# First stage: residual add and statistics ahead of VectorE's ternary weight steps, third attention's key product behind the up-products

**Trace summary.** How to read it: one execution, slowest core, us unless ns; L and a number is a source line. 1 busy time by engine, 2 the same in 40 slices (tenths; PEclk the granted TensorE clock), 3 DMA queues, 4 the chain that set the end, 5 groups by cost and what they waited for, 6 DMA issues and landing times.

```text
span 362.6 us, 5654 instructions; the slowest of 8 cores (355.0 to 362.6 us)
## 1 busy us (share of the span) xinstructions
PE 301.8 (83%) x2100; PEld 180.5 (50%) x2102; DVE 212.9 (59%) x491; ACT 197.5 (54%) x417; POOL 127.2 (35%) x133
## 2 busy tenths in 40 slices
PE   2886697679799997989887886999977598899993
PEld 2553264534234343446644644789854486434441
DVE  2699844446477676654548862333334665459982
ACT  2220325536598880366519976778833695226552
POOL 3425454260000001056224943444512292306562
PEclk9996699899899998999579998999998755689998
DMA  8992000060345630000000000000000000000000
GB/s 153 319 319 113 0 0 3 0 232 0 118 127 220 231 116 2 0 3 2 3 0 0 2 1 2 0 2 0 3 3 0 2 2 2 0 2 0 0 4 29
DMA packets 3363, 18.24 MB, mean 50 GB/s; under 512 B 639, under 2 KB 895, under 8 KB 1799
## 3 DMA queue, kind: packets, MB, share of 16 engines
q1 hardware_dynamic: 3191, 17.63, 15.2%
q10 hardware_dynamic: 144, 0.25, 0.2%
HBM read 17.61 MB, written 0.26 MB: 49 GB/s over the span
## 4 chain that ended last, share of the span: by engine, by line
PE 53%; DVE 19%; ACT 14%; issue 6%; POOL 4%; DMA 2%; POOLq 0%; SPq 0%; ACTq 0%; DVEq 0%
PE PS L1745 6%; PE PS L1369 5%; PE PS L1373 5%; PE PS L1375 5%; PE PS L1374 5%; ACT MA L790 3%; DMA ROW<-in_rows 2%; DVE MA L1102 2%; PE PS L1737 2%; POOL MA L468 2%; PE PS L1739 2%; PE PS L1738 2%; PE PS L1857 2%; PE PS L1602 1%; PE PS L1636 1%
## 5 line engine op out<-in xcount | busy, mean ns | idle before, releaser
L402 POOL TENSOR_TENSOR ARS<-AVE,EXPO 128x4 f32<-128x4 f32 x8 | 8.1, 1016 | 83.2 <-DVE AVE L883 83.2
L498 POOL TENSOR_TENSOR MA<-MA 120x1024 f16<-120x1024 f32 x12 | 25.4, 2127 | 28.4 <-ACT MA L694 28.3
L1745 PE MATMUL PS<-MA,W 128*128 128x512 f32 x64 | 33.1, 607 | 0.0
L1369 PE MATMUL PS<-SELX 128*128 128x512 f16 x86 | 28.0, 472 | 1.3 <-ACT SET L644 1.3
L717 ACT ACTIVATE MA<-PS,B1P 128x512 f32<-128x512 f32 x32 | 21.9, 686 | 12.4 <-PE PS L1745 8.0
L546 POOL TENSOR_TENSOR MA<-MA 128x512 f16<-128x512 f32 x16 | 18.5, 1158 | 24.6 <-ACT MA L846 24.6
L1102 DVE TENSOR_REDUCE MA<-PS 128x4 f32<-128x480 f32 x32 | 19.5, 652 | 11.0 <-PE PS L1602 10.9
L557 ACT ACTIVATE ANT<-PS 128x256 f32<-128x256 f32 (+2 forms) x15 | 6.4, 426 | 33.1 <-PE PS L1559 15.1
L557 ACT ACTIVATE MA<-PS 128x512 f32<-128x512 f32 (+3 forms) x37 | 16.2, 456 | 13.8 <-PE PS L1585 7.4
L688 ACT ACTIVATE MA<-PS 120x1024 f32<-120x1024 f32 x16 | 16.4, 1025 | 6.3 <-PE PS L1636 6.0
L1239 DVE SCALAR_TENSOR_TENSOR MA<-PS,BUS,MA 128x256 f32<-128x256 f32 x16 | 7.7, 484 | 19.4 <-ACT MA L767 19.4
(11 more groups left out here) (382 smaller groups left out, 905.8 us busy)
## 6 DMA issues: line engine op xcount, KB each, us to landing
AA<-in_split SPq DMA_DIRECT2D x9, 1024.0 KB, 4.9
W<-in_w SPq DMA_DIRECT2D x2, 2048.0 KB, 19.7
MA<-in_mid SPq DMA_DIRECT2D x1, 1216.0 KB, 13.0
SELX<-in_select SPq DMA_DIRECT2D x1, 512.0 KB, 16.9
ROW<-in_rows SPq DMA_DIRECT2D x1, 449.0 KB, 8.5
EAR<-in_early SPq DMA_DIRECT2D x1, 384.0 KB, 5.7
X<-in_x SPq DMA_DIRECT2D x1, 256.0 KB, 3.6
LAT<-in_late SPq DMA_DIRECT2D x1, 256.0 KB, 16.7
```

The costliest lines, as they stand in the source:

```text
L498: pool.tensor_tensor(ETL[u % 3][0:S2], ET[u % 2][0:S2], ETH[u % 3][0:S2], ALU.subtract).then_inc(sem["at_etl"], 1)
L1369: mm(bank(k), SELX[:, SEL_QH, 0, :], SELX[:, SEL_QH, :, :], start=True, stop=True)
L1745: mm(bank((4, 0)[(e - 1) % 2]), W2[:, e - 1, c, :], HID[:, c, :], start=(c == 0), stop=(c == 3)).then_inc(sem["m1_dn_ps"], 1)
```

**Timings so far.**

| what | value |
|---|---|
| median of 3 runs | 365.14 us (364.93 to 366.2) |
| profiled execution, its own time | 364.45 us |
| its span, slowest core (core 6) | 362.6 us |
| spans of the 8 cores, 0 to 7 | 359.8, 357.5, 362.0, 359.3, 355.0, 360.8, 362.6, 357.2 us |
| mean granted TensorE clock of the cores | 0.894 (core 6) to 0.925 (core 1) |
| busy in core 6's span: PE, DVE, ACT, POOL | 83%, 59%, 54%, 35% |

**Reference program.**

```python
# attention of layer 0: softmaxed q and k, kv product, then
out = q + einsum(q, kv) * D_inv
x = x + (out @ Wp.T + bp)
# feed-forward of layer 0 on the layer-normed x
def _bitlinear(x, w_latent):
    scale = clip(mean(abs(w_latent), axis=1, keepdims=True), 1e-05, None)
    tern = clip(round(w_latent / scale), -1.0, 1.0)
    w = w_latent + (tern - w_latent)
    return x @ (w * scale).T
h = _bitlinear(x, w_fc) + gate * (x @ v.T @ fast_b.T @ u.T)
r = maximum(h, 0.0)
x = x + _bitlinear(r * r, w_proj)
# layer 3, much later: k = ctx @ Wk + bk, whose product is made early
```

**Patch.** VectorE: the residual add, the statistics and the norm move ahead of most of the weight steps. One step (`half` subtracted) stays before the add, one (`w` subtracted) stands between statistics and norm, and the other two, WFC and BDA, follow the norm. TensorE: the key product `k3` moves from before the transposes to behind the four up-products; two warm-up products (128x512 bf16, results unused) stand before the transposes and two behind them. ScalarE's eviction of `k3` and VectorE's low part of it move behind the ReLUs and behind the squares. `PREP` follows the new order on ScalarE.

```diff
 # VectorE
                 dve.tensor_tensor(OO[:, :, :], OO[:, :, :], QK[:, 0, :, :], ALU.add).then_inc(sem["a1_o"], 1)
                 step(dve.tensor_tensor(ABS[:, 0, :], ABS[:, 0, :], half, ALU.subtract))
-                step(dve.tensor_tensor(ABS[:, 0, :], ABS[:, 0, :], w, ALU.subtract))
-                step(dve.tensor_tensor(ABS[:, 0, :], ABS[:, 0, :], w, ALU.add))
-                step(dve.tensor_tensor(ABS[:, 0, :], ABS[:, 0, :], SCL[0], ALU.mult))
-                dve.wait_ge(*ready("low_ps"))
-                dve.scalar_tensor_tensor(WFC[:, :], bank(7), GATE, ABS[:, 0, :], ALU.mult, ALU.add).then_inc(by("wfc"), 1)
-                dve.wait_ge(*ready("bda_ps"))
-                dve.tensor_tensor(BDA[:, :], bank(4, 0, D), early("bd"), ALU.mult).then_inc(by("bda"), 1)
                 after("proj_ps")
                 after("xb")
                 dve.tensor_tensor(x[:, :, :], bank4(3), x[:, :, :], ALU.add).then_inc(sem["a1_x"], 1)
                 after("x", 1)
                 stats(v, "a1", 1, x)
+                step(dve.tensor_tensor(ABS[:, 0, :], ABS[:, 0, :], w, ALU.subtract))
                 norm(v, "a1", 1, x)
+                step(dve.tensor_tensor(ABS[:, 0, :], ABS[:, 0, :], w, ALU.add))
+                step(dve.tensor_tensor(ABS[:, 0, :], ABS[:, 0, :], SCL[0], ALU.mult))
+                dve.wait_ge(*ready("low_ps"))
+                dve.scalar_tensor_tensor(WFC[:, :], bank(7), GATE, ABS[:, 0, :], ALU.mult, ALU.add).then_inc(by("wfc"), 1)
+                dve.wait_ge(*ready("bda_ps"))
+                dve.tensor_tensor(BDA[:, :], bank(4, 0, D), early("bd"), ALU.mult).then_inc(by("bda"), 1)
...
-                dve.wait_ge(*ready("k3h"))
-                dve.scalar_tensor_tensor(KHL["a3"][:, 1, :], bank(7, 0, NB * S2), vec("bk3"), ...).then_inc(by("k3l"), 1)
                 for c in range(4):
                     after("relu", c + 1)
                     dve.scalar_tensor_tensor(R2[:, c, :], ...).then_inc(sem["a1_sq"], 1)
+                dve.wait_ge(*ready("k3h"))
+                dve.scalar_tensor_tensor(KHL["a3"][:, 1, :], bank(7, 0, NB * S2), vec("bk3"), ...).then_inc(by("k3l"), 1)
                 after("dn_ps")
 # ScalarE: "act.activation(KHL["a3"][:, 0, :], bank(7, ...), ACT.Identity, bias=vec("bk3"))" with its two waits
 # moves from before the "betar" eviction to behind the four ReLUs of the up-products
 # TensorE
                 beta_rows(1).then_inc(by("betar_ps"), 1)
-                pe.wait_ge(loaded["late"], 16)
-                pe.wait_ge(*ready("wfc"))
-                mm(bank(7, 0, NB * S2), late("k3"), CT[:, :, :], start=True, stop=True).then_inc(by("k3_ps"), 1)
+                warm_up(1, 2)
                 inc(turned(0, AN, "a1_xn", NB + 1), "xn_ps")
+                warm_up(1, 2)
                 after("xnt", 2)
                 pe.wait_ge(*ready("wfc"))
                 for c in range(4):
                     inc(mm(bank((1, 2, 3, 0)[c]), WFC[:, 128 * c:128 * c + 128], ANT[:, :, :], start=True, stop=True), "h_ps")
+                pe.wait_ge(loaded["late"], 16)
+                mm(bank(7, 0, NB * S2), late("k3"), CT[:, :, :], start=True, stop=True).then_inc(by("k3_ps"), 1)
```

More of the change, by code:

```diff
@@ L107 @@
     pool=("ones", "k2l", "va2", "va2", "betas", "wpj", "slot_rs", "slot_xn", "w1g", "va3", "va3", "w1g"),
-    scalar=("k2h", "fbv", "a8x", "abs", "a1w", "half", "o2", "k3h", "betar", "ke2", "ke2", "ke2", "ke2", "w1h", "ke3", "ke3", "ke3", "ke3", "set", "set",
+    scalar=("k2h", "fbv", "a8x", "abs", "a1w", "half", "o2", "betar", "k3h", "ke2", "ke2", "ke2", "ke2", "w1h", "ke3", "ke3", "ke3", "ke3", "set", "set",
             "w1h") + ("wh",) * PIECES,
@@ L595, in _ @@
             copy(ANT[:, :, :], bank4(2), "a1_ot")
-            act.wait_ge(loaded["keep"], 16)
-            act.wait_ge(*ready("k3_ps"))
-            act.activation(KHL["a3"][:, 0, :], bank(7, 0, NB * S2), ACT.Identity, bias=vec("bk3")).then_inc(by("k3h"), 1)
             act.wait_ge(*ready("betar_ps"))
@@ L609, in _ @@
                 act.activation(R1[:, c % 2, :], bank((1, 2, 3, 0)[c]), ACT.Relu).then_inc(sem["a1_relu"], 1)
+            act.wait_ge(loaded["keep"], 16)
+            act.wait_ge(*ready("k3_ps"))
+            act.activation(KHL["a3"][:, 0, :], bank(7, 0, NB * S2), ACT.Identity, bias=vec("bk3")).then_inc(by("k3h"), 1)
             def keys(stage, k):
@@ L988, in a1 @@
                 step(dve.tensor_tensor(ABS[:, 0, :], ABS[:, 0, :], half, ALU.subtract))
+                after("proj_ps")
+                after("xb")
+                dve.tensor_tensor(x[:, :, :], bank4(3), x[:, :, :], ALU.add).then_inc(sem["a1_x"], 1)
+                after("x", 1)
+                stats(v, "a1", 1, x)
                 step(dve.tensor_tensor(ABS[:, 0, :], ABS[:, 0, :], w, ALU.subtract))
+                norm(v, "a1", 1, x)
                 step(dve.tensor_tensor(ABS[:, 0, :], ABS[:, 0, :], w, ALU.add))
@@ L996, in a1 @@
                 dve.tensor_tensor(BDA[:, :], bank(4, 0, D), early("bd"), ALU.mult).then_inc(by("bda"), 1)
[L997 to L1002, removed]
                 for k in range(8):
@@ L1027, in a1 @@
                 dve.tensor_tensor(CSQ[:, :], vec("cent", 0, E3), vec("cent", 0, E3), ALU.mult).then_inc(by("cents"), 1)
-                dve.wait_ge(*ready("k3h"))
-                dve.scalar_tensor_tensor(KHL["a3"][:, 1, :], bank(7, 0, NB * S2), vec("bk3"), KHL["a3"][:, 0, :], ALU.add,
-                                         ALU.subtract).then_inc(by("k3l"), 1)
                 for c in range(4):
@@ L1036, in a1 @@
                                              ALU.max, ALU.mult).then_inc(sem["a1_sq"], 1)
+                dve.wait_ge(*ready("k3h"))
+                dve.scalar_tensor_tensor(KHL["a3"][:, 1, :], bank(7, 0, NB * S2), vec("bk3"), KHL["a3"][:, 0, :], ALU.add,
+                                         ALU.subtract).then_inc(by("k3l"), 1)
                 after("dn_ps")
```

**Effect.** Run time went up by 0.75%.

| | before | changed |
|---|---|---|
| median over all executions | 365.0 us (20) | 368.33 us (20) |
| ratio, 95% interval | | 1.0075 [1.0045, 1.0106] |
| profiled execution: own time, span of the slowest core | 364.45, 362.6 us | 368.04, 366.2 us (cores 3 and 7) |
| mean span of a core, with its standard error | 359.5 +- 0.1 us (348 cores) | 361.3 +- 0.3 us (140 cores) |
| scatter of those spans (standard deviation) | 2.4 us | 3.1 us |

In some executions the cores of one die run at a lower granted clock and some per cent longer; the medians include these executions and the ratio leaves them out, and the last two rows, and the same numbers for the experiments, are means that I worked out over the cores of undisturbed dies (every core's granted clock above 0.87, no span above 368.5 us). For the kernel before, these rows take the executions that were timed beside the experiments.

The account below looks back on a forecast made before the run. One serial chain from projection to down-products was taken to set the time. Core 6's net gain of 0.3 to 0.5 us and core 2's loss of about 0.5 left the maximum nearly unmoved: 365.0 us, range 363.5 to 366.5.

Parts of the forecast that it names:

- The early add takes a wait of 1.8 us away on core 6: Residual add on VectorE: projection ready at 33.3 us, add only at 35.04; the change removes this wait of 1.8 us.
- Two steps and WFC behind the norm give about 1.1 us back: Between norm and up-products: three operations of about 0.75 us each; up-products start about 2.3 us after the norm's end, not 1.2.
- One step hides under POOL's power: Between add and norm: one weight step runs during POOL's power, so add to norm stays 3.34 us.
- Core 6 gains 0.7 us up to the up-products, core 2 loses 0.2: Start of the up-products: core 6 at 40.0 us against 40.68, core 2 at 44.5 against 44.30.
- The key product ahead of the down-products costs 0.2 to 0.4 us: Behind the up-products on TensorE: key product of 1.63 us at half clock, about 0.8 at full; loses 0.2 to 0.4 us.
- the way to a slower time that was named as the strongest: Most slow cores like core 2, key product at half clock: each loses about 1.2 us, kernel takes 366.3 us.
- The up-products stay at half clock, as before: Four up-products on TensorE: 6.56 us before, expected at half clock again, with or without warm-ups, since TensorE idles before them.
- The maximum over the cores hardly moves: Whole kernel: core 6 gains 0.3 to 0.5 us net, core 2 loses about 0.5, so the slowest core's time hardly changes.

**Why the prediction failed: VectorE's new tail was sized too short, and what it does to TensorE's clock was not counted.**

The kernel got slower, 368.33 against 365.0 us at the medians, ratio 1.0075 [1.0045, 1.0106]; forecast were 365.0 us in a range up to 366.5, and a chance of 0.8 for no change. The cause is VectorE's new order, in which the weight steps stand behind the residual add. With VectorE's order left old and only the key product moved, the kernel took 365.16 us (1.0022 [0.9986, 1.0057]) and a core's mean span was 359.1 us; with the new order beside the same move and no warm-ups it was 360.9, a difference of 1.8 +- 0.5. With the warm-ups in both it was 359.1 us in the old order and 361.3 in the new. With the three steps around and behind the norm left out, it fell to 357.7 us.

- *The early add takes a wait of 1.8 us away on core 6.* Right: the add followed the projection after 0.10 us on the mean of the cores, 1.60 before.
- *Two steps and WFC behind the norm give about 1.1 us back.* Right: from the norm's start to the up-products 3.37 us, 2.31 before.
- *One step hides under POOL's power.* Wrong. Beside the step the power took 1.39 us instead of 1.02, and the norm started 3.80 us behind the add instead of 3.35; with the step put ahead of the add it was 1.02 and 3.36 us again. The Trainium skill, GPSIMD Engine Reference, § Specifications, says that GpSimd's SBUF interfaces are shared with VectorE and contended by VectorE's instructions with two SBUF inputs, as this step has; the trace agrees, 1.02 against 1.39 us.
- *Core 6 gains 0.7 us up to the up-products, core 2 loses 0.2.* The first step that failed. The way from projection to up-products in the new order was sized at 3.34 + 1.12 + 2.3 us, which is 6.76 (the forecast went on with 6.7); it took 7.27 on every core, the hidden step being most of the difference. Against 7.4 us on core 6 and 6.5 on core 2 before, the gain is 0.1 and the loss 0.8. On the mean of eight cores nothing moved (7.26 and 7.27 us), where the forecast's 6.76 would have been a gain of 0.5: in the profiled executions the new order gained on the four cores where the add had waited longest for VectorE (1.8 to 2.8 us) and lost on the four others, and of eight cores the slowest counts.
- *The key product ahead of the down-products costs 0.2 to 0.4 us.* Wrong, and the way to a slower time that was named as the strongest (1.2 us lost on slow cores) rested largely on it. At full clock it took 0.97 us, not 0.8, and it ran in the time in which the down-products wait for the last square: 1.49 us between the products, 1.41 before.
- *The up-products stay at half clock, as before.* The second step that failed, and the one that lost time against the kernel before. They were at half clock in both kernels, but for how much of their time wasn't asked, nor what the shift does further on. The new order puts a longer wait right ahead of them (1.42 us for WFC on six of eight cores, against 0.69 for the eviction). On five cores the clock fell 0.65 to 0.77 us ahead of their start and half clock lasted 6.1 to 6.2 us into them; they took 6.7 us there. On four cores of the kernel before it fell 2.0 to 2.1 us ahead and lasted 4.7 to 4.8 us into them, and they took 6.0 to 6.1.

  It isn't the fall alone that counts: on one core of the changed kernel it came 0.57 us ahead, but the clock was back 2.8 us into them, and they took 5.08; and without warm-ups the clock was at half long before and came back as late. The mean rose from 5.88 to 6.22 us, and one more fall of the clock, 16 to 27 us behind the start of the up-products and at 1.2 to 1.6 us a time, was met on four cores instead of one (mean of the stretch behind the second residual add 17.87 to 18.42 us, and 18.98 without warm-ups). Why the clock falls and comes back there, and not earlier, the runs don't show.

  The Trainium skill, TensorE: Matmul & The Clock Gate, § Part 1, has the half rate as the state that follows inactivity, on a monitor that isn't reset by the kernel. The trace agrees in part: half clock comes at another place in the program on each core, and behind stretches with gaps, but on core 7 it began after 2 us in which TensorE was busy for 1.55.
- *The maximum over the cores hardly moves.* Wrong: the mean rose by 1.8 us and the scatter of the cores from 2.4 to 3.1 us.

How far the clock is the cause was tried too. With more warm-ups in the gaps all cores ran the up-products at full clock, 3.67 us, and the kernel still took 1.0064 [1.0022, 1.0105] of the time before: VectorE came to the squares only when the up-products had ended. The clock of the up-products alone is thus worth 0.7 +- 0.4 us of the 1.8; at full clock VectorE's tail is in the way.

In the profiled executions of the kernel before and the changed one the first stage took 0.9 us more (from the end of the projection to the residual add of the second attention, 36.30 to 37.24 us) and what follows it 1.2 more. In the pair that differs in VectorE's order alone, with the key product moved and no warm-ups, the stage took 35.72 and 37.83 us, 2.1 more, of which 0.4 is a later start of the up-products, 0.5 their time and 1.1 the stretch behind the second residual add; what follows took 1.0 less. The program behind the stage is the same in all four and took 288.0 to 289.2 us with no regard to the order. So that the order costs about 1.8 us is shown, and in that pair all of it lies in the first stage, most of it at half clock; how it divides over many executions stays open, with one profile for each kernel.

**What to carry over.**

Work moved from the front of a wait to behind it is free only as far as it fits into the next wait of its consumer (here the transposes and their eviction: WFC fitted, two more steps of 0.69 us didn't). Take the sum for every core, since the slowest of eight counts, and a reorder that gives all cores the same path helps those that had waited longest and hurts the others. And where a burst of matmuls runs partly at half clock, look at how long that part is before and after the change: with the longer wait ahead of it, it grew on most cores here. Filling the wait gives back only what the next engine in the chain can follow.

**What the runs showed of the hardware.**

- The clock answers to small shifts. Cores of one program took 5.1 to 6.7 us for the same four up-products in the changed kernel, though these followed the projection after the same 7.27 us.
- Four warm-ups were worth 1.1 us on the up-products where these followed without a gap (4.56 us against 5.70 without), and nothing where 1.4 us of waiting came between (6.22 us with and without). Five and four brought them to 3.67 us on every core.
- What warm-ups saved at the up-products came back later: 19.4 instead of 17.9 us behind the second residual add with VectorE's old order, and a mean span of 359.1 us with and without them.
- Half clock could stay through busy stretches: with no warm-ups and the new order, one core was at half from 24.6 to 51.9 us, though TensorE was busy for all of 30 to 32 us and 46 to 52 us.
- POOL's power on 128x4 elements took 1.02 us ahead of this norm alone, and 1.39 to 1.40 us beside one VectorE step of 0.68 us with two SBUF inputs.
